# Alternating scores and values step by step in a fused attention and FFN block on eight cores

### What does this kernel compute?

```python
x = L0_attn_x                                  # (8, 2048, 1024)
h = layernorm(x)
q = (h @ Wq.T).reshape(b, t, 8, 256)
kv_latent = h @ Wkv_down.T                     # rank 64
k = (kv_latent @ Wk_up.T).reshape(b, t, 8, 256)
v = (kv_latent @ Wv_up.T).reshape(b, t, 8, 256)
attn = softmax(einsum('bqhd,bkhd->bhqk', q, k) * 256 ** -0.5, axis=-1)
out = einsum('bhqk,bkhd->bqhd', attn, v).reshape(b, t, 2048)
x = x + out @ Wo.T
h = layernorm(x)
x = x + (silu(h @ wg.T) * (h @ wu.T)) @ wd.T   # wg, wu, wd: int weights / 127, hidden 3072
```

### Which lines change?

In `attend`, each of the two steps of a round now issues its scores and, right behind them, the values of one earlier step (two earlier steps in round 2 of a unit). Before, the scores of both steps came first. Round 1 of a unit has no values, before and after. Everything else is the same, the work between the rounds too.

```diff
                 s = u * NKC + 2 * g
-                scores(s)
-                scores(s + 1)
-                if u > 0 and g == 0 or g > 2:
-                    values(s - 2)
-                    values(s - 1)
-                elif g == 2:
-                    for i in range(4, 0, -1):
-                        values(s - i)
+                for i in (0, 1):
+                    scores(s + i)
+                    if u > 0 and g == 0 or g > 2:
+                        values(s + i - 2)
+                    elif g == 2:
+                        values(s + 2 * i - 4)
+                        values(s + 2 * i - 3)
```

### What did one profiled run look like?

One profiled execution on the slowest core, in us unless ns is written; L12 is line 12 of the kernel. 1 busy time (PEld: TensorE's weight loads), 2 busy tenths in 40 slices (PEclk: granted clock), 3 DMA queues, 4 the chain that ended last, 5 costly groups with the idle time before them and its releaser, 6 DMA issues.

```text
span 870.2 us, 11935 instructions; the slowest of 8 cores (862.6 to 870.2 us)
## 1 busy us (share of the span) xinstructions
PE 827.1 (95%) x3960; PEld 345.9 (40%) x3960; DVE 339.2 (39%) x432; ACT 329.4 (38%) x388; POOL 54.5 (6%) x104
## 2 busy tenths in 40 slices
PE   7688999998999999999999999999999999999998
PEld 2233333332333333344444444444444444444443
DVE  1554446765665875654112112222221121122222
ACT  1356778887888888433111110000111111110000
POOL 8000000000000000011100000000200000000000
PEclk9999999999999999999999999999999999999999
DMA  8999923000000011009631322000571221001223
GB/s 117 163 165 203 236 73 97 2 1 1 1 1 1 1 23 27 2 5 141 98 49 24 49 32 42 1 1 0 74 120 26 48 42 32 1 0 49 98 102 140
DMA packets 25751, 49.77 MB, mean 57 GB/s; under 512 B 1760, under 2 KB 5856, under 8 KB 25696
## 3 DMA queue, kind: packets, MB, share of 16 engines
q0 software_dynamic: 17264, 32.25, 24.6%
q1 hardware_dynamic: 8432, 16.78, 5.7%
HBM read 72.88 MB, written 8.39 MB: 93 GB/s over the span
## 4 chain that ended last, share of the span: by engine, by line
PE 83%; ACT 7%; issue 5%; DVE 2%; DMA 2%; ACTq 0%; POOL 0%; DVEq 0%; POOLq 0%
PE pm L507 19%; PE ps L464 13%; PE ps L469 13%; PE ps L316 6%; PE pu L469 6%; PE pu L464 6%; ACT att L536 6%; PE pu L330 6%; PE pu L332 5%; PE pm L303 3%; PE pm L339 2%; DMA xh<-x 2%; PE pm L224 2%; DVE xh L597 1%; PE pm L273 1%
## 5 line engine op out<-in xcount | busy, mean ns | idle before, releaser
L536 ACT ACTIVATE att<-ps 128x1024 bf16<-128x1024 f32 x256 | 247.5, 1022 | 68.6 <-PE ps L316 67.6
L507 PE MATMUL pm<-hid,att 128*128 128x512 bf16 x768 | 166.1, 379 | 2.4 <-DVE hid L751 2.4
L562 ACT ACTIVATE kva<-ps 128x512 bf16<-128x512 f32 x64 | 38.1, 596 | 248.9 <-PE ps L464 248.9
L507 PEld LDWEIGHTS pm<-hid,att 128*128 128x128 bf16 x768 | 75.0, 98 | 93.5 <-issue 3.4
L316 PE MATMUL ps<-att,kva 64*128 64x512 bf16 x512 | 88.7, 386 | 20.8 <-ACT att L536 16.5
L751 DVE SCALAR_TENSOR_TENSOR hid<-ps,kva 128x512 bf16<-128x512 f32 x64 | 44.0, 691 | 160.0 <-PE ps L469 160.0
L330 PE MATMUL pu<-att,kvt 128*128 128x512 bf16 x256 | 99.4, 388 | 1.7 <-ACT att L536 1.6
L332 PE MATMUL pu<-att,kvt 128*128 128x512 bf16 x256 | 98.5, 385 | 0.0
L777 DVE TENSOR_TENSOR xr<-pm,xr 128x512 f32<-128x512 f32 x64 | 44.3, 692 | 124.2 <-PE pm L507 124.2
L316 PEld LDWEIGHTS ps<-att,kva 64*128 64x128 bf16 x512 | 27.0, 93 | 93.3 <-issue 87.3
L464 PE MATMUL ps<-xh,wgu 128*128 128x512 bf16 x256 | 60.5, 379 | 0.0
(11 more groups left out here) (98 smaller groups left out, 643.5 us busy)
## 6 DMA issues: line engine op xcount, KB each, us to landing
xr<-x SPq DMA_DIRECT2D x4, 2048.0 KB, 17.7
out<-xr SPq DMA_DIRECT2D x7, 1024.0 KB, 4.5
att<-wd POOLq DMA_DIRECT2D x24, 256.0 KB, 12.1
xh<-x POOLq DMA_DIRECT2D x4, 1024.0 KB, 28.2
xr<-wq POOLq DMA_DIRECT2D x8, 512.0 KB, 42.9
hid<-wo POOLq DMA_DIRECT2D x8, 512.0 KB, 68.2
wgu<-wg POOLq DMA_DIRECT2D x12, 256.0 KB, 4.1
wgu<-wu POOLq DMA_DIRECT2D x12, 256.0 KB, 4.9
```

The lines of the kernel that those rows point to most:

```text
L507: m = e.matmul((M0, M1)[i % 2], WD[:, c * 1024 + o * 128:c * 1024 + (o + 1) * 128], hid_at(c, tb), start=(c == 0), stop=(c == NHALF - 1))
L536: e.activation(PT[s % NP], PS[s % 2], AF.Exp, scale=SC_ATTN).then_inc(a_exp, 1)
L562: e.activation(SILU[n % 4], GU[n % 3][0], AF.Silu, scale=INV127).then_inc(a_silu, 1)
```

### What were the times without the change?

| what | value |
| --- | --- |
| median of 3 runs | 871.8 us |
| the profiled execution, its own time | 872.5 us |
| its span, slowest core | 870.2 us (cores 862.6 to 870.2) |
| TensorE matmul busy | 827.1 us (95%) |
| ScalarE busy | 329.4 us (38%) |
| VectorE busy | 339.2 us (39%) |
| stretch 230 to 280 us (attention): TensorE, ScalarE busy | 46.57 and 42.48 of 50 us |
| stretch 480 to 860 us (FFN): TensorE busy | 377.58 of 380 us |

### What was expected?

TensorE's work was taken to pace attention's heavy rounds, with two-deep score buffers costing the rest. Shape changes add 20 us, filled waits return 12, net 8, taken as 6 because ScalarE-bound rounds hide some: 877.5 us, range 869 to 884.

### Faster or slower?

The kernel needs nearly the same time, 0.23% less.

With the change the kernel takes 869.2 us against 871.3 us before (medians of 20 runs each); the ratio is 0.9977, with a 95% interval of 0.9968 to 0.9986. It is a little faster, about 2 us, where 6 us slower was forecast. Executions in which the cores of one die ran several per cent slower, whatever the kernel, are left out of every time and ratio here.

A forecast was written before the change was run, and what follows sets the result against it.

The forecast's parts named there:

- Each change between 64-row scores and 128-row values costs 0.10 us: TensorE in attention: each switch of matmul shape costs about 0.10 us, adding 0.16 to 0.20 us for a round.
- The changes add 20 us: Attention: 112 of the 128 rounds have values, so the added changes of shape cost about 20 us.
- The waits give back at most 12 us: TensorE's 38 waits before scores, 16.0 us in all: values fill them and about 12 us come back at most.
- the two long idles: Among TensorE's waits before scores, three are long, like one of 1.76 us; about 0.43 us of such can be filled.
- Light rounds: Attention's light rounds: need about 2.13 us of TensorE against 2.18 on average now, so get no slower.
- The clock was left to the other side: TensorE's clock, only in the faster case: shorter idle stretches keep it up, worth some 3 us.
- The rival in the prediction: Attention: shape changes cost half (10 us), waits give 12, clock some 3; about 867 us; chance of faster 0.18.
- The FFN is untouched: The FFN, over half of the span: the change leaves it as it was.

### Why was the prediction wrong?

It forecast 877.5 us, 6 us slower, and the kernel became 2 us faster. The main cause of the gain is TensorE's clock. Attention runs in 16 units of 8 rounds. In two of these rounds, the first of units 8 and 12, TensorE waits through ScalarE's Ln and Exp for the layernorm, 1.76 us. Before the change most cores then ran for 3.4 us at 1.2 instead of 2.4 GHz, 13 times in 16. The change puts the values of one step into that idle, which leaves 1.22 us, and in the profiled execution no core fell to half clock there. Two matmuls without use put into the same idle of the kernel before, nothing else changed, gave 867.3 us (ratio 0.9965), at least as much as the change with its 0.9977; the change with just these two rounds left in the old order gave 871.1 us (1.0004), so the other 126 rounds bring nothing on balance.

In the change this shorter idle is what kept the clock up in unit 12: with the old order put back in these rounds, 6 of 8 cores fell to half clock there. In unit 8 none did even then, so there the change did it by making the work ahead of the unit about 1.7 us longer: the idle then falls where no change of the clock came.

The steps one by one:

- **Each change between 64-row scores and 128-row values costs 0.10 us, 0.16 to 0.20 us for a round: right.** Heavy rounds went from 2.37 to 2.42 us up to 2.58. The Trainium skill, "TensorEngine Tiling (Array Packing)", section Key Properties, says that a switch of tiling mode drains TensorE; the traces fit that, with the 0.10 us, but don't show the drain itself.
- **The changes add 20 us: about right.** Of the 105 rounds with values outside unit 0, the 67 that had no wait between their scores got 10.0 us longer together, with the cores without half clock as the measure of before. Another 36, with such a wait, got 9.0 us shorter though 16 us of waiting went, so they too had some 7 us added. (Round 0 of unit 0 has no values either, so it is 111 rounds and not 112, and 871.8 and 6 make 877.8 us and not 877.5; neither matters.)
- **The waits give back at most 12 us, net 8 us slower: this is the step that failed in the sum.** The profile books a wait from the modelled end of the matmul before, 0.39 us after its start, but the next one could have started 0.22 us after it. A wait shown as 0.26 us made the two scores 0.64 us apart instead of 0.23, so 0.41 was to be had. In the 36 rounds these gaps come to 16 us, where the prediction counted about 11; the two long idles gave 0.4 us each, as forecast, and rounds 1 lost 0.8 us. Light rounds, forecast at 2.13 us against 2.18, took 2.15. Apart from the clock, attention from unit 1 to the start of the last round got 0.9 us longer (275.0 to 275.9 us), that last round 0.6 us more, and unit 0 about 0.6 us: 2 us in all, where 8 were added up and 6 forecast.
- **The clock was left to the other side, with some 3 us: the size was about right, but it had no place in the sum.** Stretches at half clock in units 8, 12 and 15 cost 1.1 to 3.9 us a core, 2.7 on average, and all of them went. 2 less 2.7 leaves 0.7 us faster. The mean over the cores fell by 1.5 us in the profiled executions (866.8 to 865.3), the rest being the start of the kernel, which scatters. The kernel's time is that of its slowest core; in the profiled execution of before that one had three of the stretches, 3.8 us, and went from 870.2 to 867.8 us. The rival in the prediction, 867 us, named this, but together with changes of shape at half their cost, which didn't hold. The dip stood in the timeline that the prediction was made from: behind the 1.76 us idle, a pair of matmuls took 1.06 us instead of 0.59. The page's clock row didn't show it, since a slice of 22 us with 3.4 us at half clock is still above 90%.
- **The FFN is untouched: right.** From the last scores to the end it is 518.1 us before and 517.9 after, as means over the cores.

What stays open is from which length of idle on a stretch comes: it did with 1.76 us and not with 1.22 us, and nothing between was tried. That unit 8 of the change keeps its clock even with the long idle rests on one execution.

### What carries over to other kernels?

Look at the granted clock in short stretches behind each of TensorE's longest idles, on every core, before costing a reordering: a shorter idle may be worth the clock behind it, and a few matmuls put into the idle can test that alone. Half clock can also come or go because work ahead of an idle moved it in time, by 1.7 us here, so a clock that stays up doesn't by itself show that the idle got short enough. Take what a wait costs from start to start of the matmuls, not from the idle that the profile books. Alternating between tile shapes paid here only where TensorE had slack: with only the light rounds of units 4 to 15 alternating, the ratio to the kernel before was 0.9946 (0.9926 to 0.9966), against 0.9977 (0.9968 to 0.9986) with all of them.

### What did the runs show of the hardware?

An idle of 1.76 us inside a stream that is otherwise full was followed, on 13 of 16 occasions over the cores, by 3.4 us at half clock, which cost 1.1 to 1.6 us of time; with 1.22 us idle it came in none of 16, in the change as with two unused matmuls in the gap. It isn't the length alone: with every other round alternating, 1.76 us was followed by it on none of 8 cores in one unit and on 6 of 8 in another. Over six kernels that differ only in the order of these rounds or in two added matmuls, the changes of clock on one core lay equal steps apart, and half clock came when the idle was 1.76 us and the next place for a change of that core's clock lay 2.15 to 3.33 us behind the unit's first scores (19 of 19), never with the place elsewhere (0 of 13), and never with 1.22 us (0 of 64, of which 25 had the place there). The Trainium skill, "TensorE: Matmul & The Clock Gate", section What's actually happening, says that a monitor of TensorE's activity sets one of two rates; the traces agree on the two rates, with the granted clock at 0.5 or 1 and 512-column matmuls 0.43 or 0.22 us apart.
